# A mixture round placed ahead of the second weight panel's low halves in a graph transformer layer

## What was changed

SyncE issues the loads of round 0's blocks, and the loads of the first four diagonal tiles of the edge counts, ahead of weight panel 1 and no longer behind it. GpSimd makes round 0 first, and then the four low halves of panel 1. ScalarE's roundings of rounds 0 to 2 are attached to earlier h tiles (`MIX_AT`: h tile index to the numbers of the roundings); those of round 3 stay where they are.

```diff
             sp.wait_ge(*made(("q", 23)))
-            load_panel(1, wh_pan[1])
             for p in range(2):
                 sp.wait_ge(m_st[p], 48 * KC)
-            for c in range(3):
-                sp.wait_ge(q_st[c], 16 * KC)
...
             for t in range(4):
                 load_own(t)
+            load_panel(1, wh_pan[1])
+            for c in range(3):
+                sp.wait_ge(q_st[c], 16 * KC)
             for n in range(16):
...
-            panel_lo(1)
-
             for k in range(4):
...
                         pool.tensor_tensor(own[:, n % 4, :], own[:, n % 4, :], ident[:], ALU.add).then_inc(c_own, 1)
+                if k == 0:
+                    panel_lo(1)
...
-            MIX_AT = {3: (0, 1), 4: (2, 3), 6: (4,), 7: (5, 6), 8: (7,), 9: (8,), 10: (9, 10), 11: (11,), 12: (12,),
+            MIX_AT = {0: (0, 1), 1: (2, 3), 5: (4,), 6: (5, 6), 7: (7,), 8: (8,), 9: (9, 10), 10: (11,), 12: (12,),
                       13: (13, 14), 14: (15,)}
```

## The computation

```python
def reference(x, src, dst, ...):
    edge_index = jnp.stack([src, dst])
    xn = _layernorm(x, axis=-1)
    x = x + gnn(xn, edge_index, W, b) + mix(xn, Wq, bq, Wk, bk, Wv, bv, Wo, bo, P)
    x = x + ffn(_layernorm(x, axis=-1), Wg, Wu, Wd, Wr, temperature)
    return x

def gnn(x, edge_index, W, b):        # with self loops added to the edges
    h = jnp.einsum('nd,od->no', x, W) + b
    msg = norm[:, None] * h[col]     # norm from the nodes' degrees
    return jax.ops.segment_sum(msg, row, num_segments=num_nodes)

def mix(x, ...):                     # linear attention
    kv = jnp.einsum('bhsm,bhsd->bhmd', k_prime, v)
    attn = jnp.einsum('bhsm,bhmd->bhsd', q_prime, kv)
    return attn @ Wo.T + bo
```

## Where the time went without the edit

| | before |
|---|---|
| median of 3 runs, us | 1085.24 (1084.15 to 1086.44) |
| profiled execution, us | 1084.87 |
| its span, us | 1083.1 |
| TensorE busy | 1062.4 us (98%) |
| GpSimd busy | 349.5 us (32%) |
| ScalarE busy | 290.0 us (27%) |
| mean granted TensorE clock | 0.995 |
| TensorE on the chain that ended last | 94% |

### Profiler output for the unedited kernel

How to read it: one execution, slowest core, us unless ns; L and a number is a source line. 1 busy time by engine, 2 the same in 40 slices (tenths; PEclk the granted TensorE clock), 3 DMA queues, 4 the chain that set the end, 5 groups by cost and what they waited for, 6 DMA issues and landing times.

```text
span 1083.1 us, 15216 instructions
## 1 busy us (share of the span) xinstructions
PE 1062.4 (98%) x5527; PEld 882.0 (81%) x5527; DVE 536.7 (50%) x1152; ACT 290.0 (27%) x445; POOL 349.5 (32%) x225
## 2 busy tenths in 40 slices
PE   8999999999999999999959999999999999999998
PEld 7887778887878888888848888887788888888887
DVE  6944666676641222332427657967334212214684
ACT  5320211112232234321222223267222212202221
POOL 4000011122130025375500249955108744500151
PEclk9999999999999999999989999999999999999999
DMA  7303011222233386645595567766045556205912
GB/s 270 98 30 108 13 35 53 62 69 72 70 121 88 141 313 244 234 146 174 169 324 207 204 189 215 197 170 183 1 161 196 206 179 218 64 24 224 378 66 110
DMA packets 135933, 163.17 MB, mean 151 GB/s; under 512 B 8534, under 2 KB 102578, under 8 KB 130738
## 3 DMA queue, kind: packets, MB, share of 16 engines
q1 hardware_dynamic: 135282, 160.33, 44.9%
q10 hardware_dynamic: 576, 1.84, 0.4%
HBM read 107.70 MB, written 54.45 MB: 150 GB/s over the span
## 4 chain that ended last, share of the span: by engine, by line
PE 94%; DVE 3%; DMA 1%; SPq 1%; ACT 1%; issue 1%; ACTq 0%
PE ps L1890 9%; PE ps L1892 9%; PE ps L1891 9%; PE ps L2225 7%; PE ps L2226 7%; PE ps L2227 7%; PE ps L2136 6%; PE ps L2137 6%; PE ps L2138 6%; PE ps L2159 4%; PE ps L2165 4%; PE ps L2056 3%; PE ps L2058 3%; PE ps L2057 3%; PE ps L1900 2%; PE ps L2002 2%
## 5 line engine op out<-in xcount | busy, mean ns | idle before, releaser
L1890 PE MATMUL ps<-w_hi,xnH 128*128 128x512 f32 x464 | 184.6, 398 | 0.0
L1892 PE MATMUL ps<-w_hi,xnL 128*128 128x512 f32 x464 | 180.9, 390 | 0.0
L1891 PE MATMUL ps<-w_lo,xnH 128*128 128x512 f32 x464 | 180.7, 389 | 0.0
L892 POOL TENSOR_TENSOR acc<-acc,cw 128x320 f32<-128x320 f32 x40 | 35.7, 893 | 252.6 <-ACT cw L1096 251.4
L1890 PEld LDWEIGHTS ps<-w_hi,xnH 128*128 128x128 f32 x464 | 87.1, 188 | 18.7
L1892 PEld LDWEIGHTS ps<-w_hi,xnL 128*128 128x128 f32 x464 | 87.1, 188 | 18.6
L1891 PEld LDWEIGHTS ps<-w_lo,xnH 128*128 128x128 f32 x464 | 87.2, 188 | 17.1
L1841 DVE TENSOR_TENSOR prd<-ps,wB 128x512 f32<-128x512 f32 (+1 forms) x24 | 14.2, 593 | 144.5 <-PE ps L2227 105.4
L2056 PE MATMUL ps<-xnH,w_hi 128*128 128x512 f32 (+1 forms) x192 | 68.1, 355 | 0.0
L2225 PE MATMUL ps<-x2H,guH 128*128 128x512 f32 (+1 forms) x192 | 67.7, 352 | 0.4 <-ACT wT L1334 0.4
L2226 PE MATMUL ps<-x2L,guH 128*128 128x512 f32 (+1 forms) x192 | 67.6, 352 | 0.0
(11 more groups left out here) (474 smaller groups left out, 2243.8 us busy)
## 6 DMA issues: line engine op xcount, KB each, us to landing
cR<-c_d SPq DMA_DIRECT2D x20, 640.0 KB, 5.0
foldin<-in SPq DMA_DIRECT2D x32, 256.0 KB, 2.7
guR<-in SPq DMA_DIRECT2D x16, 512.0 KB, 6.8
w_raw<-in SPq DMA_DIRECT2D x14, 512.0 KB, 6.3
c_d<-cw SPq DMA_DIRECT2D x40, 160.0 KB
wdq<-in SPq DMA_DIRECT2D x6, 1024.0 KB, 7.6
qR<-qT_d SPq DMA_DIRECT2D x20, 256.0 KB, 4.9
wd_d<-wd1H SPq DMA_DIRECT2D x5, 1024.0 KB, 6.5
```

The source lines that it names most:

```text
L1890: pe.matmul(target, xnH[:, kc, cols], wH[w][:, kc, :], start=(kc == 0), stop=False)
L1891: pe.matmul(target, xnH[:, kc, cols], wL[w][:, kc, :], start=False, stop=False)
L1892: mm = pe.matmul(target, xnL[:, kc, cols], wH[w][:, kc, :], start=False, stop=(kc == KC - 1))
```

## Forecast, written ahead of the run

TensorE was taken to bound the kernel, idle once for 11.1 us ahead of the seven products. Gains of 3.5 + 0.9 = 4.4 us gave 1085.2 - 4.4 = 1080.8 us, between 1077.5 and 1084.5 us.

## Timing with the edit

New time over old: 0.9987, so close to no change.

| | before | after |
|---|---|---|
| median, us | 1085.2 (20 runs, 1084.15 to 1086.44) | 1083.43 (20 runs, 1081.3 to 1086.01) |
| ratio to before | | 0.9987 (0.9981 to 0.9993) |
| span of the profiled execution, us | 1083.1 | 1082.2 |

The change makes the kernel faster, by 1.4 us by the ratio and 1.8 us by the medians, where 4.4 us were forecast. That is 0.13%, less than the 0.2% for which the forecast gave a chance of 0.80.

A forecast was written before the change was run, and what follows sets the result against it.

The forecast's parts named there:

- TensorE's idle time hangs on the end of the rounds, through the queries' loads.: Ahead of the seven products: the end of the mixture rounds sets the end of TensorE's 11.1 us idle time, nearly one for one.
- Round 1's reloads are hidden: 3.5 us.: GpSimd's round 1: reloads pass under the low halves, so its four sums take about 5.4 us, not 8.96, 3.5 us less.
- Round 0, counted from 450 us at its old length of 17.4 us, and low halves of 10.8 us, put round 1's start at 478.2 us or up to 1 us sooner.: On GpSimd: 450.0 + 17.4 + 10.8 = 478.2 us, so round 1 starts where it did before or up to 1 us sooner.
- the 0.9 us that went into the forecast: Second term of the gain, 3.5 + 0.9 = 4.4 us, beside the claim that round 1 starts up to 1 us sooner.
- the way to a slower time: Round 0's roundings wait for the later panel piece and their stores: 1089 us; slower by over 0.2% had chance 0.07.
- One microsecond off the chain is one off the time.: After round 1: nothing later takes the 4.4 us back, so TensorE's idle time falls from 11.1 to about 6.7 us.

## Afterwards

### Why the prediction was wrong

The forecast was 1080.8 us, 4.4 us under the kernel before. Measured were 1083.43 us, faster by 1.8 us by the medians and 1.4 us by the ratio (0.9987, 0.9981 to 0.9993). The range, 1077.5 to 1084.5 us, held the time, but the gain was less than half of the forecast, and the chance of 0.80 stood on faster by over 0.2% where 0.13% was measured.

**Main cause of the measured outcome.** The only long idle time of TensorE in this part, ahead of the seven products, shrank from 11.1 to 9.1 us, because the mixture rounds ended sooner and with them the loads of the queries behind them started at 536.54 in place of 538.90 us. The rounds ended sooner because round 1's block loads now pass under GpSimd's low halves of the second weight panel (its four sums take 5.74 in place of 8.96 us). The gain stayed small because round 0 and the panel's load now stand in the DMA queue together. That made the round 2.4 us longer, and the low halves behind it took 0.45 us longer, which is more than the 1.5 us by which the round starts ahead of the old place of the low halves: round 1 starts 1.4 us later and not sooner. In the two traces another 0.9 us went to products at half the clock; the timed executions don't confirm that share.

- *TensorE's idle time hangs on the end of the rounds, through the queries' loads.* Right: 2.4 us sooner at the loads gave 2.0 us sooner at the products.
- *Round 1's reloads are hidden: 3.5 us.* Right, and 0.3 us too much: 8.96 - 5.74 = 3.2 us. The forecast took four sums back to back at 5.4 us, where round 0's took 5.7 us in the kernel before.
- *Round 0, counted from 450 us at its old length of 17.4 us, and low halves of 10.8 us, put round 1's start at 478.2 us or up to 1 us sooner.* This step failed. The sum gives 478.2 against 478.26 us, which is 0.1 us; the 0.9 us that went into the forecast had no row behind it. Round 0 took 19.8 us, the low halves 11.3 us, and round 1 started at 479.62 us: a loss of 1.4 us in place of a gain of 0.9. The old length had been measured with the panel's 2 MB already landed. In the six kernels with round 0 made first, it lasted 16.6 us in the two where the panel's load was wholly ahead of the round's blocks or wholly behind the round, and 18.9 to 19.9 us in the four where it was in the queue at the same time. The best evidence is a pair that differs only in that place: 19.2 us with the panel's pieces between the stores, 16.6 us with the panel behind them. In the changed kernel the loss lies ahead of the round's first low half, 8.5 us after its first sum, where it was 5.8 us before and 5.4 us with the load out of the way: ScalarE's first rounding stood behind the panel's first piece, which came at 454.76 us. The prediction saw that order and set it as the way to a slower time, but its sum allowed for it only by counting the round from 450 us. Nor was it the order alone: with the roundings put ahead of the panel's pieces, the first store took 8.9 us to land behind the panel and round 1 started at 480.2 us. The Trainium skill, in "DMA: Bandwidth & Descriptors", section "Queues, rings and completion order", says that each DMA engine takes the descriptors of one issuing engine's row in the order of its ring. By that rule a store issued behind 2 MB of loads waits for them to pass; the trace agrees, with 8.9 us against 2.3 us for the shortest store of the same 256 KB. With the pieces between the stores a piece of 512 KB went out 0.4 to 0.5 us behind each store, and the next rounding still came 4.1 and 4.5 us after the second and third store were issued, against 2.7 and 3.1 us with the panel behind the round. So loads behind a store seem to lengthen it too, which the order of the ring alone doesn't account for; no run isolates this.
- *One microsecond off the chain is one off the time.* The prediction put the clock at nothing, without a reason. In the two traces this failed. TensorE sat idle for 11.1 us before and for 9.1 us after, and each time it ran its first products at 1.2 GHz, one per 0.43 us: 7 without the change and 12 with it. That took 0.9 of the 2.0 us, which leaves 1.1 us at the second token and 0.9 us in the span. With TensorE kept busy through the idle time there was no half clock in either kernel, and the changed one was 2.6 us ahead at the same point of the trace. That the half clock costs time is also shown by the times: the added matmuls took the kernel before from 1085.39 to 1082.81 us. That it costs the changed kernel more is not: there they saved 1.1 us (1083.43 to 1082.33 us). The Trainium skill, in "TensorE: Matmul & The Clock Gate", section "What's actually happening", says that the throttled state is the default and activity releases it; the runs agree, as the half clock stood behind the idle time and was gone with the added matmuls.

The sum as measured: -1.36 (round 1 starts later) + 3.22 (its sums) + 0.50 (rounds 2 and 3, a difference that no run isolates) = 2.36 us at the queries' loads; 2.0 us at the products; 1.1 us behind the half clock in the traces. The times say 1.4 to 1.8 us.

What stays open: in the kernel with only the roundings moved ahead, round 1 started 0.6 us later than with the change, but its rounds ended 2.0 us later (the last low half at 535.89 and 533.90 us). The additional wait lies in round 2's stores (3.59 and 2.89 us ahead of its last low half); why they land later wasn't tried. It need not come from the edit: the changed kernel with the added matmuls, the same up to that point, waited 3.59 us there too. How many products run at half the clock in other executions of the two kernels stays open. Why the low halves take 11.3 us behind round 0 and 10.8 us ahead of it wasn't tried, nor was the panel's load on another engine's queue.

### What to carry to other kernels

Work moved into an engine's idle time takes its transfers along: look at what is in the DMA queue in that stretch before an old duration is used for it, since a chain that waits for small stores can be held by the large load beside them. Where removing a wait uncovers another that ends at the same moment, look for a common cause; here it was the 2 MB load. TensorE's idle time here had a tail at half the clock, of 1.5 to 2.4 us in the traces, and a shorter idle time had no shorter tail; matmuls that nobody reads took the tail away. A difference of 1 us between two traces is checked against the spread of the executions, here 4.7 us, before it is called the change's.

### What the runs showed of the hardware that had not been expected

- The return of the full clock isn't at a fixed distance from the restart, and it doesn't follow the length of the idle time. After 5.8, 6.8, 9.1, 10.0, 10.8 and 11.1 us of idle time the first twelve products took 5.29, 4.87, 5.29, 5.28, 4.60 and 4.36 us (panel behind the round; load order put back; change; pieces between the stores; roundings first; before), against 2.86 and 2.89 us with TensorE kept busy.
- The same 256 KB store from SBUF to DRAM landed in 2.3 us, or in 8.9 us behind four loads of 512 KB that were issued from 2 us ahead of it on.
